# Two layers of cross-attention and experts on one core: a lead of four steps instead of five, keys, values and half of the last experts started in other places

**Profile.** One profiled execution on the slowest core, in us unless ns is written; L12 is line 12 of the kernel. 1 busy time (PEld: TensorE's weight loads), 2 busy tenths in 40 slices (PEclk: granted clock), 3 DMA queues, 4 the chain that ended last, 5 costly groups with the idle time before them and its releaser, 6 DMA issues.

```text
span 292.4 us, 6627 instructions
## 1 busy us (share of the span) xinstructions
PE 249.6 (85%) x2530; PEld 186.0 (64%) x2530; DVE 150.4 (51%) x455; ACT 123.0 (42%) x233; POOL 55.4 (19%) x81
## 2 busy tenths in 40 slices
PE   0989889989589989989967798797956999999994
PEld 0346566768256878988846655565636477777774
DVE  5914457762642656547525764877252633333343
ACT  0544455654228445645530156454510534432430
POOL 2600000010070063072032342544601000000000
PEclk9999999998569999999995589999976699999999
DMA  8993000000013024120101000000000011110102
GB/s 251 406 384 130 3 4 4 7 4 2 0 36 99 11 64 129 36 65 27 34 23 30 2 4 4 3 4 4 2 1 0 0 36 38 36 38 7 47 21 72
DMA packets 13999, 15.15 MB, mean 52 GB/s; under 512 B 1400, under 2 KB 12800, under 8 KB 13712
## 3 DMA queue, kind: packets, MB, share of 16 engines
q1 hardware_dynamic: 12192, 12.42, 12.7%
q0 software_dynamic: 736, 1.77, 2.1%
q10 hardware_dynamic: 1040, 0.52, 0.7%
HBM read 10.65 MB, written 3.93 MB: 50 GB/s over the span
## 4 chain that ended last, share of the span: by engine, by line
PE 73%; DVE 14%; issue 7%; ACT 2%; DMA 2%; POOL 1%; POOLq 0%; SPq 0%; DVEq 0%; ACTq 0%
PE ps L931 12%; PE ps L1159 10%; PE ps L1168 10%; PE ps L1115 7%; PE ps L843 6%; PE ps L1105 5%; PE ps L971 4%; DVE mx L588 4%; PE ps L863 4%; PE ps L939 4%; DMA wa<-in_wa 2%; PE ps L983 2%; PE ps L998 1%; PE ps L904 1%; PE ps L849 1%
## 5 line engine op out<-in xcount | busy, mean ns | idle before, releaser
L588 DVE TENSOR_REDUCE mx<-ps 128x4 f32<-128x512 f32 x64 | 41.2, 687 | 34.4 <-PE ps L931 34.4
L433 ACT ACTIVATE PT<-ps 128x512 f32<-128x512 f32 x64 | 35.7, 590 | 37.0 <-PE ps L939 37.0
L931 PE MATMUL ps<-k,q 32*128 32x128 f32 x512 | 42.2, 308 | 10.0 <-DVE mx L588 6.3
L931 PEld LDWEIGHTS ps<-k,q 32*128 32x128 f32 x512 | 36.0, 210 | 20.3 <-DVE mx L588 11.8
L939 PE MATMUL ps<-q,k 32*128 32x128 f32 x512 | 40.0, 298 | 0.0
L825 DVE SCALAR_TENSOR_TENSOR xr<-ps,gates,xr 128x128 f32<-128x128 f32 x64 | 18.0, 345 | 37.8 <-PE ps L1168 37.8
L537 ACT ACTIVATE work<-ps,w 128x512 f32<-128x512 f32 x32 | 21.9, 687 | 32.9 <-PE ps L1159 32.0
L1168 PEld LDWEIGHTS ps<-w,work 128*128 128x128 f32 x256 | 30.8, 192 | 6.5 <-issue 6.3
L939 PEld LDWEIGHTS ps<-q,k 32*128 32x128 f32 x512 | 33.6, 200 | 1.7 <-issue 1.1
L1159 PE MATMUL ps<-xT,w 128*128 128x512 f32 x64 | 32.9, 643 | 0.0
L1168 PE MATMUL ps<-w,work 128*128 128x128 f32 x256 | 31.1, 275 | 0.0
(11 more groups left out here) (147 smaller groups left out, 301.9 us busy)
## 6 DMA issues: line engine op xcount, KB each, us to landing
proj<-in_proj SPq DMA_DIRECT2D x1, 2048.0 KB, 11.5
fc<-in_fc SPq DMA_DIRECT2D x1, 2048.0 KB, 11.6
slots_x<-zeros SPq DMA_DIRECT2D x2, 704.0 KB, 13.3
slots_y<-ys SPq DMA_DIRECT2D x22, 64.0 KB
w<-in_w SPq DMA_DIRECT2D x8, 129.0 KB, 2.1
w<-in_w SPq DMA_DIRECT2D x8, 128.0 KB, 2.1
q<-mT SPq DMA_DIRECT2D x64, 2.0 KB
wr<-in_wr SPq DMA_DIRECT2D x1, 848.5 KB, 7.2
```

The costliest lines, as they stand in the source:

```text
L433: nc.scalar.activation(PT[:, j % PTR, :], ps[:, ring_at(layer, ("st", j)), :], ACT.Exp, scale=SCALE).then_inc(b_done, 1)
L588: nc.vector.tensor_reduce(mx[:, b, g:H:4], ps[:, j % 3, :].rearrange("p (k m) -> p k m", m=M), axis=AX, op=ALU.max).then_inc(s_top, 1)
L931: ins = mm(ps[:, (2 * n + i) % 3, P * k:P * k + P], q4[r:r + 32, k, L * b:L * b + L], k4[r:r + 32, k, M * b:M * b + M], start=True, stop=T ...
```

**Old kernel.**

| what | value |
|---|---|
| time, median of 3 runs | 296.95 us (295.26 to 297.96) |
| the profiled execution, its own time | 294.2 us |
| its span | 292.4 us |
| mean granted clock of TensorE | 0.924 |
| busy: PE, DVE, ACT, POOL | 249.6, 150.4, 123.0, 55.4 us |
| chain of waits, shares | PE 73%, DVE 14%, issue 7%, ACT 2%, DMA 2% |

**Task.**

```python
# x: (8, 128, 128), ctx: (8, 128, 96), all fp32; 16 heads of 8, 8 experts
x = x + xattn0(layernorm(x), ctx)      # softmax(q k^T / sqrt(8)) v, then Wo
x = x + moe_top1(layernorm(x))         # expert = argmax(x @ router_w.T)
                                       # square(relu(x @ fc[e])) @ proj[e].T, width 512
x = x + xattn1(layernorm(x), ctx)      # as above; scores clipped; if any weight is NaN: 1/128
x = x + dense_moe_top2(layernorm(x))   # below
def dense_moe_top2(x):                 # every expert computes every row
    probs = softmax((x @ Wg + bg) / 5.0)
    vals, idx = top_k(probs, 2)
    gates = mask(vals, idx) / (sum + 1e-9)
    h = gelu(x @ W1[e] + b1[e])        # width 256
    return sum_e gates[e] * (h @ W2[e] + b2[e])
```

**Modification.** The lead is four steps, so each attention has 23 steps instead of 24; since both kinds of scores now fall on the same parity, the transposed scores take their row groups in swapped order (FLIP). The maxima of a block go in one transfer. Layer 0's late query projections move to steps 4 to 6. Layer 1's first three score steps have a PSUM bank per score tile. Its keys 0 to 3, the first half's router and expert choice move into the drain of the first attention, its values behind the keys and around the first gathered tile, evacuated by ScalarE. In the last stage w1 and w2 for all eight experts are held in the space of the first layer's expert weights, loaded during the second attention; the work is ordered half by half (16 pieces, `idx`), and the first half's layer norm, gate scores and two expert products are issued in the drain.

```diff
-LAG = 5
+LAG = 4
...
-        w1 = sb("w1", [P, 2, F1 + C1])
-        w2 = sb("w2", [P, 2, C1, D])
+        w1 = fc[:].rearrange("p e f -> p (e f)")[:, 0:E * (F1 + C1)].rearrange("p (e f) -> p e f", e=E)
+        w2 = proj[:].rearrange("p e c d -> p (e c d)")[:, 0:E * C1 * D].rearrange("p (e c d) -> p e c d", e=E, c=C1)
...
-        y_bank = lambda half: (4 * B + half) % 3
-        K_BANK = [[0, 1, 2, 3, 4, 5, 6, 3], [4, 5, 6, 7, 4, 5, 6, 7]]
-        Q_BANK = [[5, 6, 7, 3, 6, 3, 5, 4], [2, 6, 7, 1]]
-        V_BANK = [[5, 4], [6, 7]]
-        LN_BANK = [[4, 4], [0, 2], [1, None], [4, 5]]
-        ROUTE = 1
-        H_BANK, XT_BANK, Y_BANK = (3, 4), 5, 0
+        y_bank = lambda layer, half: (2, 1 if layer == 0 else 7)[half]
+        o_step = lambda b: VLAG + 2 * b + (3 if VLAG % 2 and 2 * b + 8 <= 2 * B else 2)
+        Q_STEP = {4: (4,), 5: (5,), 6: (6, 7)}
+        QS = lambda layer, i: 4 * layer + i
+        FLIP = 2 * (1 - LAG % 2)
+        K_BANK = [[0, 1, 2, 3, 4, 5, 6, 3], [0, 2, 1, 2, 3, 4, 5, 6]]
+        S_BANK = lambda layer, j: j if layer == 1 and j < 6 else j % 3
+        Q_BANK = [[5, 6, 7, 3], [2, 6, 7, 0]]
+        V_BANK = [[5, 6], [7, 6]]
+        LN_BANK = [[4, 4], [1, 2], [0, None], [0, 6]]
+        LG_BANK = (1, 7)
+        GT_BANK = (6, 7)
+        UP_BANK = ((3, 4), (5, 0))
+        DN_BANK = (1, 2)
+        ROUTE = 0
+        H_BANK, XT_BANK, Y_BANK = (3, 4), 5, 1
...
             def shift_rows(layer):
                 for b in range(B):
                     sp.wait_ge(m_sb, BB(layer, b))
-                    for k in range(4):
-                        sp.dma_start(q4[DH:P:32, k, L * b:L * b + L],
-                                     mT[4 * k:4 * k + 4, b % TRR, :]).then_inc(t_row[b % TRR], 16)
+                    sp.dma_start(q4[DH:P:32, :, L * b:L * b + L], mT[:, b % TRR, :]).then_inc(t_row[b % TRR], 16)
+                    if layer == 1 and b >= 1:
+                        expert_weights(b - 1)
+
+            def expert_weights(e):
+                sp.dma_start(w1[:, e, :], w1_in[:, e, :]).then_inc(s_w12[e], 16)
+                sp.dma_start(w2[:, e], w2_in[:, e]).then_inc(s_w12[e], 16)
...
                 sp.dma_start(slots_y[t // HT][t % HT * P:(t % HT + 1) * P, :], ys[:, t % YR, :]).then_inc(y_out[t % YR], 16)
 
-
+            sp.wait_ge(fc_rdy, TILES)
+            sp.wait_ge(yt_ps, TILES)
             shift_rows(1)
-            for e in range(2, E):
-                sp.wait_ge(dn_ps, 2 * (e - 1))
-                sp.dma_start(w1[:, e % 2, :], w1_in[e]).then_inc(s_w12[e % 2], 16)
-                sp.dma_start(w2[:, e % 2], w2_in[e]).then_inc(s_w12[e % 2], 16)
+            expert_weights(E - 1)
...
             for j in range(4 * B):
+                if j == 2:
+                    rsqrt(2, 1)
                 if j == 6:
                     add_bo(1, 0)
...
 
+            def values_evac(half):
+                act.wait_ge(v_ps, 2 + half + 1)
+                src = ps[:, V_BANK[1][half], :].rearrange("p (q g x) -> p q g x", g=4, x=16)
+                dst = vaug[:].rearrange("p b (c j g) x -> p (b c) j g x", c=2, j=2)
+                for j in range(2):
+                    ins = nc.scalar.activation(dst[:, 8 * half:8 * half + 8, j, :, 8 * j:8 * j + 8],
+                                               src[:, :, :, 8 * j:8 * j + 8], ACT.Copy)
...
-                    if layer == 0 and n == 18:
+                    if layer == 0 and n == 17:
                         ln_evac(1, 0)
+                    if layer == 0 and n == 16:
+                        keys_evac(1, 0)
+                    if layer == 0 and 18 <= n <= 20:
+                        keys_evac(1, n - 17)
+                    if layer == 1 and n == 19:
+                        ln_evac(3, 0)
+                    if layer == 1 and n == 21:
+                        gate_exp(0)
+
+            def gate_exp(half):
+                act.wait_ge(lg1_sub, half + 1)
+                sl = slice(4 * half, 4 * half + 4)
+                nc.scalar.activation(pr[:, sl, :], lg[:, sl, :], ACT.Exp, scale=1.0 / TEMP).then_inc(lg1_exp, 1)
...
-            for i in range(6):
-                keys_evac(1, i)
-            ln_evac(1, 1)
+            keys_evac(1, 4)
+            keys_evac(1, 5)
             keys_evac(1, 6)
             keys_evac(1, 7)
             act.wait_ge(eid_rdy, 1)
             act.wait_ge(s_fc, 32)
             fc_copy(0)
+            ln_evac(1, 1)
             fc_copy(1)
+            values_evac(0)
+            values_evac(1)
...
+            for idx in range(2 * E):
+                e = idx % E
+                act.wait_ge(s_w12[e], 32)
+                for c in range(C1):
+                    act.wait_ge(up_ps, C1 * idx + c + 1)
+                    if idx >= 2:
+                        act.wait_ge(dn_ps, idx - 1)
+                    nc.scalar.activation(hT[:, idx % 2, c, :], ps[:, UP_BANK[idx % 2][c], :], ACT.Gelu,
+                                         bias=w1[:, e, F1 + c:F1 + c + 1]).then_inc(hT_rdy, 1)
+                if idx == 3:
+                    ln_evac(3, 1)
+                if idx == 5:
+                    gate_exp(1)
+                if idx == 6:
+                    gates_evac(0)
+                if idx == 11:
+                    gates_evac(1)
...
                         clip_tops(b)
                     if n == 16:
                         add_and_stats(0)
-                    if layer == 0 and n == 18:
+                    if layer == 0 and n == 17:
                         ln_normalise(1, 0)
-                    if not odd and VLAG + 2 <= n <= VLAG + 2 * B:
-                        norm((n - VLAG - 2) // 2)
-                    if odd and VLAG + 3 <= n <= VLAG + 1 + 2 * B:
-                        ot((n - VLAG - 3) // 2)
-                    if layer == 1 and n in (15, 23):
+                    if layer == 0 and n == 19:
+                        choose(0)
+                    for b in range(B):
+                        if n == o_step(b) + 1:
+                            ot(b)
+                    for b in range(B):
+                        if n == o_step(b):
+                            norm(b)
+                    if layer == 1 and n in (15, 22):
                         guarded(n // 16)
                     if layer == 0 and n == 20:
-                        choose(0)
-                    if layer == 0 and n == 21:
                         place(0)
+                    if layer == 0 and n == 22:
+                        place_experts(0)
+                    if layer == 1 and n == 17:
+                        ln_normalise(3, 0)
+                    if layer == 1 and n == 20:
+                        gate_logits(0)
+                add_and_stats(1)
                 if layer == 1:
-                    ln_normalise(3, 0)
-                add_and_stats(1)
+                    gate_probs(0)
+                    gate_tops(0)
+                    gate_values(0)
                 ln_normalise(2 * layer + 1, 1)
 
...
+            def gate_logits(half):
+                sl = slice(4 * half, 4 * half + 4)
+                dve.wait_ge(lg1_ps, half + 1)
+                link(nc.vector.tensor_tensor(lg[:, sl, :], ps[:, LG_BANK[half], 0:32].rearrange("p (b e) -> p b e", e=E),
+                                             wcol(1, "bg").unsqueeze(1).to_broadcast([P, 4, E]), ALU.add))
+                link(nc.vector.tensor_reduce(m1[:, sl], lg[:, sl, :], axis=AX, op=ALU.max))
+                nc.vector.tensor_tensor(lg[:, sl, :], lg[:, sl, :], m1[:, sl].unsqueeze(2).to_broadcast([P, 4, E]),
+                                        ALU.subtract).then_inc(lg1_sub, 1)
+
+            def gate_probs(half):
+                sl = slice(4 * half, 4 * half + 4)
+                dve.wait_ge(lg1_exp, half + 1)
+                link(nc.vector.tensor_reduce(gsum[:, sl], pr[:, sl, :], axis=AX, op=ALU.add))
+                link(nc.vector.reciprocal(gsum[:, sl], gsum[:, sl]))
+                link(nc.vector.tensor_tensor(pr[:, sl, :], pr[:, sl, :], gsum[:, sl].unsqueeze(2).to_broadcast([P, 4, E]), ALU.mult))
+
+            def gate_tops(half):
+                sl = slice(4 * half, 4 * half + 4)
+                link(first_max(pr, m1, oh2, sl))
+                link(nc.vector.scalar_tensor_tensor(p2[:, sl, :], oh2[:, sl, :], -2.0, pr[:, sl, :], ALU.mult, ALU.add))
+                link(first_max(p2, m2, gates, sl))
+
+            def gate_values(half):
+                sl = slice(4 * half, 4 * half + 4)
+                link(nc.vector.tensor_tensor(gates[:, sl, :], gates[:, sl, :], oh2[:, sl, :], ALU.add))
+                link(nc.vector.tensor_tensor(gates[:, sl, :], gates[:, sl, :], pr[:, sl, :], ALU.mult))
+                link(nc.vector.tensor_tensor(gsum[:, sl], m1[:, sl], m2[:, sl], ALU.add))
+                link(nc.vector.tensor_scalar(gsum[:, sl], gsum[:, sl], GATE_EPS, None, ALU.add))
+                link(nc.vector.reciprocal(gsum[:, sl], gsum[:, sl]))
```

(221 more changed lines are left out.)

161 lines of the change are left out of this document (37 added, 124 removed).

**Effect.** Change in run time: -6.8%.

| | before | after |
|---|---|---|
| time, median of all ten executions each | 294.81 us (292.51 to 299.92) | 278.50 us (272.77 to 284.55) |
| ratio of the times, 95% interval | | 0.932 (0.927 to 0.936) |
| the profiled execution, its own time | 294.2 us | 273.8 us |
| its span | 292.4 us | 272.0 us |
| mean granted clock of TensorE | 0.924 | 0.960 |

The kernel became 20 us faster (0.932 of 296.95, the time before that the prediction started from, is 276.7 us). Some executions of either kernel ran slower at a lower clock and are left out of the ratio, which is why the ratio of the two medians is nearer to 1; the others took 272.8 to 274.2 us after. TensorE's busy time fell by 12.8 us although both kernels have 2530 matmul instructions: the same number of instructions took less time.

The account below looks back on a forecast made before the run. TensorE was taken to bound the kernel inside its stages and to run behind other engines between them. Terms 7 + 5 + 1 + 10 - 1 = 22 us off 297 gave 275, taken as 276 us, range 269 to 286.

Parts of the forecast that it names:

- the last seam: Second attention's output product to first downward product, 15.1 us: half 0 prepared in the drain, downward products start at once; 10 us gained.
- the low clock only as a cost of the upward products: Last seam: four upward products at the lower clock are 6.5 of its 15.1 us.
- What is given back there: Last seam: gates of half 0 hold the third downward product back about 3 us; half 1's layer norm and gate scores 2.
- The second attention: Its start: one lead step fewer and three steps no longer alternating with VectorE bring first transposed scores earlier; about 5 us.
- One step fewer of lead: Both attentions: in the first about 1 us, its lead full of projections that only move; in the second within the 5.
- The first seam: First attention's output product to first routed tile: half the keys into the drain, gathered rows bound at 88 us; 7 gained.
- The way to end slower: Maxima's transfer lands late behind weight transfers, 16 blocks wait 1 us each, clock costs 9: about 301 us; slower, chance 0.03.
- The clock, the other half of that sentence: Refilled seams, within the way to end slower: the clock falls for longer and takes 9 us.
- 1 us held back for the maxima's transfer: Both attentions: 276 us taken instead of 275, since a shorter lead can expose the transfer of the maxima a little.

**Why the prediction was right, and where its terms were not.**

The main cause of the measured outcome is the last seam. Before, 15.1 us passed between the end of the second attention's output product and the first downward product of the last experts; now the downward product follows at once (-0.2 us), and 3.7 us come back behind it. That is 11.6 of 20.4 us between the two profiled executions.

**The last seam, forecast 10 us gained of 15.1: the mechanism right, 11.6 measured.** The forecast was that with the first half prepared in the drain (the attention's steps behind its last scores) the downward products start at once. The stretch from the second attention's first scores to the last downward product fell from 138.6 to 125.3 us, by 13.4. With the first half's transposes, gate scores and two upward products put back behind the attention, but the order half by half kept, it took 129.7, and this splits the 13.4 in three. 4.3 us are the second attention's own (67.7 us before, 63.4 without the last-stage work in it). 4.6 us are the new order, in which the first experts don't wait for the second half's layer norm; before, TensorE waited 3.7 us for it (no run changes the order alone; the part is read from the stretches of these two). The remaining 4.5 us are the place in the drain: 8.9 us less gap, for 2.5 us more attention and 2.0 more behind the first downward product. They are mostly the clock: with the work behind the attention the granted clock falls from 1.00 to 0.57 as the drain ends, and output product, gate scores and two upward products take 2.05, 1.88 and 5.66 us. In a run of that kernel with five unread projections (matrix products that nobody needs, put into TensorE's waits) in the drain the same pieces take 1.13, 1.06 and 3.68 at a clock of 0.99, and product and gap together are 3.9 us shorter. That prices the clock; that the projections held it is not shown, since in that profile it fell to 0.51 ahead of them, and the whole kernel's gain by them, about 3 us, is not clear of its interval. In the kernel before, eleven such projections in this seam hold the clock at 1.00 and bring 2.6 us (ratio 0.991, 0.987 to 0.995) although they add 9.5 us of work. The forecast named the low clock only as a cost of the upward products and did not see that the work in the drain moves it.

**What is given back there, forecast 3 us of wait for the first half's gates and 2 us for layer norm and gate scores of the second half: 3.7 measured for both.** TensorE waits 1.74 us for the first half's gated sums; the second half's transposes and gate scores, now inside this stretch, are 0.4 and 0.8 us of the chain, the rest is not broken down.

**The second attention, forecast 5 us because the first transposed scores come earlier: they came 5.5 us earlier, the attention gained 1.8.** This is the term that was most wrong, for two reasons. First, the work moved into its drain (some 5 us at the full clock) was put at nothing here: without it the attention gains 4.3 us, with it 1.8. Second, the forecast took the time to the first transposed scores for the time of the stage. They come 7.4 us behind the first scores, where it was 12.9; but the second queries start only 2.0 us earlier (21.2 against 23.1 us behind the first scores). With a lead of five steps and all else as changed, the transposed scores come at 10.2 us and the queries at 20.2: the step of lead brings 2.8 us to the transposed scores and none to the queries. Behind the transposed scores stands a chain of VectorE: maxima, sum of the gathered rows, statistics, normalisation for the second queries, with VectorE busy 11.2 of 13 us. When unread projections lifted the clock there from 0.55 to 0.87, the queries came no sooner and the normalisation was what TensorE waited for (2.24 us). Those projections also held the first transposed scores back by 1.3 us; counted from there the queries came 0.7 us sooner.

**One step fewer of lead (steps with scores alone, ahead of the first transposed scores) for each attention: its price depends on what stands in the drain.** With five steps of lead in the changed kernel the stretch from the second attention's first scores to the last took as long (43.9 us against 44.0), and the first attention with the gap behind it stays within the spread, where the forecast had about 1 us. The step moves to the drain: the second one takes 29.9 us against 21.9. By an estimate from the timelines 2.5 to 3.4 us of that are the step itself; the rest goes with the clock, which falls to 0.54 in the middle of the drain, so that all that was moved there runs at that speed. The kernel takes 284.4 us (ratio 0.974, 0.965 to 0.983, against 0.932 with four). That a shorter lead is worth 8 us by itself is not shown, since the kernel before, with five steps and none of this work in its drain, drained in 20.9 us.

**The first seam, forecast 7 us gained, 1 given back, and 1 for the step: 5.8 in the profiled pair** (3.2 in the attention, 2.6 in the gap). Four executions with the same instructions there took 69.96 to 72.19 us for the two together, two of kernels that are the kernel before up to there 75.79 and 74.69; so 2.5 to 5.8 us. The forecast put half of the keys into the drain, where TensorE waits anyway; that is not borne out as a gain: with all keys back behind the attention these stretches take 71.19 us, among the others. The first product of the routed tiles came at 88.7 us, forecast 88, but not bounded by the gathered rows, as the forecast had it: the first gathered tile was transposed at 86.7 us, and the profile's chain of waits goes another way, through four scatter issues of GpSimd (78.0 to 83.0 us), the inverse root of the second half's layer norm behind them on GpSimd, and then transposes, values and router on TensorE. The number is right here by luck.

**The way to end slower, waits of 1 us for the maxima's transfer behind weight transfers on the same queue, did not come.** No wait of TensorE in either attention of the changed kernel is put down to a transfer. For the first block there was little to spare: its transposed scores started 1.9 us behind the issue of its transfer, as soon as VectorE's maximum was there; with unread projections ahead of it they waited past the maximum, most likely for the transfer. The clock, the other half of that sentence, was the right thing to fear. In the changed kernel it still fell to 0.55 from 150 to 163 us and to 0.58 from 202 to 206, but for less long than before, and it fell for longer where a part of the change was taken away: for 12 us behind the second attention with the last-stage work put back, for 15 in its drain with the longer lead.

The total came out right, 276 us forecast against 0.932 of 296.95, or 276.7, in part by luck. In the profiled pair the second attention was forecast 3.2 us too large and the first seam 1.2 too large; against that the last seam was 1.6 too small, 1 us held back for the maxima's transfer was not needed, and 1.0 us came from a start that no change was meant to shorten: the executions of the changed kernel and of its variants took 18.6 to 20.1 us up to the first scores.

**What to carry to other kernels.**

Read the granted clock of every seam between stages before a price is set on work that is moved there: here the end of one drain and the pieces behind it ran at 1.00, 0.54 or 0.57 by what stood in it, and cost half or double. Ordering the last stage so that its first half needs nothing of the second half's layer norm was worth as much (4.6 us) as putting its first work into the drain (4.5). Count the moved work where it arrives as well as where it leaves. An earlier first instruction of a pipeline is worth only what the next join of the chain (here the layer norm before the second queries) comes earlier.

**What the runs showed of the hardware.**

TensorE's clock fell to its lower level behind drains whose single waits were short: in the run with the work behind the attention the last four waits ahead of the fall that its timeline shows were 0.5 to 1.3 us each, with TensorE busy 13.1 of 17 us. In the changed kernel, busy 12.65 of 15 us ahead, it still fell for 4 us (0.58 from 202 to 206), during which one upward product took 3.41 us instead of 1.88, its time in the last stage's steady part. The same instructions don't always bring a fall: in the run with unread projections at the start of the second attention this drain ran at 1.00 and the product took 1.88 us. The Trainium skill, "TensorE: Matmul & The Clock Gate", section "HAM oscillation — how this bites in real kernels", tells of such falls between bursts of matmuls where the next operand's transfer is waited for. Here they come without one, behind short waits for VectorE and ScalarE; how many of them it takes is not shown.

Identical instructions differed: the first attention with its gap took 69.96, 70.35, 71.66 and 72.19 us in four executions of kernels that are the same up to there. The clock differed between them too: from 64 to 70 us it was 0.72 in the slowest of the four and 1.00 in the fastest.

The normalisation of four blocks on VectorE, which reads and writes SBUF, took 1.12 us alone and 1.40 (before), 2.20 (after) and 2.99 us (with the unread projections) at the start of the second attention, while GpSimd clamped weights, and in the last two also added the bias. The Trainium skill, "SBUF — State Buffer", section "Who interferes with whom", says that a VectorE instruction in a two-port mode and a GpSimd instruction exclude each other for their whole length, and counts such an operation among those that can be in that mode; the trace agrees in kind, but no run here took GpSimd's work away, so this cause is not shown.
